# Sixteen attention heads in four 32-row groups instead of 128-row tiles, in a fused cross-attention and expert kernel

## The chip, the cores and the metric

The kernel runs on one core of one Trainium2 chip. The metric is the device time of one execution in microseconds (us). Three runs of the kernel before gave 341.8 us as the median, 339.16 the lowest and 343.62 the highest. The profile is of one further execution.

## The reference

For 8 batches of 256 rows and 128 columns: a layer norm, a cross-attention of 16 heads (8 columns each) against a context of 256 rows, a residual; a second layer norm, a mixture of 8 experts (two chosen per row, hidden size 256) and a second residual.

```python
x = x + mha(_layernorm(x), ctx, ctx, Wq, bq, Wk, bk, Wv, bv, Wo, bo)
# mha, per head:  softmax(Q @ K.T / sqrt(8)) @ V, then @ Wo + bo
# ffn:  probs = softmax(x @ Wr + br); the top 2 are kept as weights cw
#       h = relu(x @ W1[e] + b1[e]);  y = h @ W2[e] + b2[e];  out = sum_e cw[e] * y
x = x + ffn(_layernorm(x), Wr, br, W1, b1, W2, b2)
```

## The kernel before

**Precision.** The scores and the experts' products are made from two-part numbers: a value is split into `hi` and `lo` of type fp32r, which TensorE multiplies in one pass, and the products of the parts are added. For the experts these are three matmuls into one bank. For the scores the parts are stacked along the contraction, so that one matmul adds all products. Four parts of 8 columns make 32 rows, and two further rows hold the negated row maximum (its `hi` and `lo`) against rows of ones in `Ks`, so that the exponent needs no subtraction.

**Where the heads lie.** `Qs` and `Ks` are `[128, 16 heads, 256]`, two of each, one per parity of the batch. All heads use the same rows: rows 0 to 31 are the parts, rows 32 and 33 the maximum, the rest of `Qs` is zero. Each matmul on them loads and multiplies all 128 rows.

**Stacking.** The rows are moved by DMA from `q_hi`, `q_lo`, `k_hi`, `k_lo` (128 partitions: 16 heads by 8), by SyncE's queue (`stack`, L341 on): for each half of the heads eight transfers of 64 KB (L360) and, from the third batch on, one of `zero_rows` (L363), which clears the old maximum. A further one (`shift`, L370) brings in the new maximum. With two buffers a half may be overwritten only when the scores of the batch two earlier have been read: `sp.wait_ge(s_ready, scores)`.

**Stages.** Five batches are in work at once. In step i, batch i is normalised and projected (a), i-1 gets its row maxima (m: scores at L936 into `turn_bank`, VectorE's maximum at L684), i-2 its probabilities (bb: scores again at L912 into `s_bank`, ScalarE's exponential at L526, then the values at L893), i-3 the output projection and the routing (cc), and i-4 the experts (dd). So there are twelve steps, 0 to 11, and one (OPENING) between 0 and 1 in which batch 1 is projected. Steps 4 to 7 are a loop of two turns with two steps each, with waits against registers; the others are written out. Batches m, bb and dd are all live in steps 4 to 8, which are called full steps below.

**Slots.** A step has 16 slots and a tail. In a slot of a full step TensorE does, in this order: two score matmuls of bb (L912), three of the second expert layer (`down`, L876, from slot 4), three of the first (`hidden`, L866, from slot 3), two score matmuls of m (L936), then in some slots one small use of the bank `misc` (transposes, projections, routing; `SLOT_OF` says which slot) and in slots 5, 6, 8, 10, 12 and 13 eight instructions of the values (L893). Slot 8 also has the experts' bias (L922), a matmul of 8 rows. The tail has the rest of the experts' tiles, values and transposes. VectorE follows with one maximum and one gate (L623) a slot, ScalarE with one exponential and one split (L504), GpSimd with the other half of the split (L446). Before the maxima's scores of slots 0 and 8 TensorE waits for the stacking of that half:

```python
if s % HG == 0:
    pe.wait_ge(stacked[m.par][s // HG], 16 * stack_dmas(m))
```

Of the kernel before, what the change touches and what calls it, by code (L numbers as in the profile page):

```python
# [4 lines left out]
F32 = mybir.dt.float32  # L5
# [7 lines left out]
H, DK = 16, 8  # L13
# [5 lines left out]
SHIFT_ROW = 4 * DK  # L19
# [29 lines left out]
PARTS_DMAS = 8  # L49
# [4 lines left out]
class Batch:  # L54


    def __init__(self, t, c):
        self.t, self.c = t, c
        self.n = 2 * t + c
        self.par = c % 2  # L60

    def back(self, lag):
        return Batch(self.t, self.c - lag)

    def live(self):
        return not isinstance(self.n, int) or 0 <= self.n < B


def stack_dmas(b):


    return (PARTS_DMAS + 1) * (b.t + b.c // 2) + PARTS_DMAS


def slots_of(i):

    if not isinstance(i.n, int) or i.n == B:
        return SLOT_OF
# [3 lines left out]
def stages(i):  # L82

    a, *later = (i.back(lag) for lag in (LAG_A, LAG_M, LAG_B, LAG_C, LAG_D))
    if isinstance(i.n, int) and i.n == OPENING:
        a = Batch(0, 1)
    elif isinstance(i.n, int) and i.n == 1:
        a = Batch(0, OPENING)
# [3 lines left out]
def head_of(n):  # L92

    g, j, c = n // HG, n // 4 % 2, n % 4
    return g * HG + c * 2 + j


def wait_alone(eng, semaphore, value):


    if not isinstance(value, int):
        value = eng.to_reg(value)
        eng.wait_ge(semaphore, 1)
    eng.wait_ge(semaphore, value)


def steps(eng, one_step):

    first, last = LAG_D, B
    for c in range(first):  # L110
        one_step(Batch(0, c))
        if c == 0:
            one_step(Batch(0, OPENING))
    with eng.Fori(first // 2, last // 2) as t:
        one_step(Batch(t, 0))
        one_step(Batch(t, 1))
    for c in range(last, STEPS):
        one_step(Batch(0, c))


def xattn_moe(nc, x, ctx_in, Wq, bq, Wk, bk, Wv, bv, Wo, bo, Wr, br, W1, b1, W2, b2, out):
    es = ExitStack()
    with es:
# [24 lines left out]
        negm_parts = sb("negm_parts", [P, 2, NT, 2, HG], F32R)  # L148
        shift_rows = sb("shift_rows", [2 * HG, 2, S], F32R)
        zero_rows = sb("zero_rows", [2 * HG, S])  # L150
# [40 lines left out]
        wk = sb("wk", [P, D])  # L191
        wv = sb("wv", [P, D])
        wo = sb("wo", [P, D])
        wr = sb("wr", [P, E])
        bq_c = sb("bq_c", [P, 1])
        bk_c = sb("bk_c", [P, 1])
# [38 lines left out]
        q_rows_ready = sem("q_rows_ready")  # L235
        k_rows_ready = sem("k_rows_ready")
# [5 lines left out]
        setup_bias2 = sem("setup_bias2")  # L242
        stat_ready = [sem("ln1_stat_ready"), sem("ln2_stat_ready")]
# [777 lines left out]
```

## Time and profile before

| what | value |
|---|---|
| median of three runs | 341.8 us |
| span of the profiled execution | 337.2 us |
| TensorE matmul busy | 276.8 us, 82% |
| VectorE busy | 207.2 us, 61% |
| ScalarE busy | 176.5 us, 52% |
| GpSimd busy | 152.7 us, 45% |
| mean granted TensorE clock | 0.954 |
| DMA | 16655 packets, 23.26 MB |

The profiled execution is given by its span, 337.2 us, from the first to the last instruction; no other time of it is shown. Busy matmuls are pipelined and overlap, so that starts of instructions say more than durations: from one start to the next is what a matmul costs in a row of them.

### The profile page before, as it was taken

The page shows a single profiled execution, that of the slowest core. Times are in us where ns is not written, and L with a number is a line of the kernel's source. Part 1 is how long each engine was busy: PE and PEld are TensorE (multiplying, and loading weights), DVE is VectorE, ACT ScalarE, POOL GpSimd, SP SyncE. Part 2 cuts the span into 40 slices and gives each one's busy share as a digit, 9 for nine tenths or more (in the row PEclk, how much of TensorE's full clock was granted, in tenths as well). Part 3 has the DMA queues.
Part 4 walks back from the last instruction along what each step waited for, and adds up shares of the span by engine and source line. Part 5 has one row for each costly group of instructions (what it writes and reads, how often), then busy time and mean ns, then how long its engine had stood idle before and what let it go on. Part 6 is the DMA issues. An engine that isn't in the chain of part 4 may idle for free.

```text
span 337.2 us, 6591 instructions
## 1 busy us (share of the span) xinstructions
PE 276.8 (82%) x2128; PEld 219.8 (65%) x2128; DVE 207.2 (61%) x546; ACT 176.5 (52%) x403; POOL 152.7 (45%) x257
## 2 busy tenths in 40 slices
PE   1249969677689995999599979998699998986795
PEld 1136646455487775888398758876687876765784
DVE  5707747548468763887278657876479745346552
ACT  3260246465447752675357654775265576634542
POOL 6665017113217550646227541764053455447674
PEclk9999979999979996999879997999599999999999
DMA  6853423511620155005520163016400300300300
GB/s 177 287 95 81 57 27 51 76 26 34 178 65 0 33 158 100 3 3 137 106 47 0 32 182 75 0 32 164 78 1 3 128 18 2 122 21 0 125 17 16
DMA packets 16655, 23.26 MB, mean 69 GB/s; under 512 B 2544, under 2 KB 14200, under 8 KB 16376
## 3 DMA queue, kind: packets, MB, share of 16 engines
q1 hardware_dynamic: 14200, 14.51, 20.6%
q10 hardware_dynamic: 2432, 8.46, 7.5%
q8 instruction: 13, 0.21, 0.3%
q14 instruction: 10, 0.08, 0.1%
HBM read 13.00 MB, written 1.11 MB: 42 GB/s over the span
## 4 chain that ended last, share of the span: by engine, by line
PE 55%; DMA 18%; SPq 9%; DVE 7%; ACT 5%; issue 3%; POOL 2%; ACTq 0%; POOLq 0%; DVEq 0%
DMA Qs<-zero_rows 11%; PE s_bank L912 9%; PE turn_bank L866 9%; PE y_bank L876 8%; PE turn_bank L936 8%; SPq L360 8%; PE o_bank L893 7%; PE misc L777 5%; DMA c_cur<-in_ctx_dram 3%; DVE g_t L623 2%; PE misc L823 2%; DMA Ks<-k_lo 2%; PE y_bank L922 1%; SPq L370 1%; PE y_bank L945 1%
## 5 line engine op out<-in xcount | busy, mean ns | idle before, releaser
L446 POOL TENSOR_TENSOR g_lo<-g_t,g_hi 128x256 fp32r<-128x256 f32 x128 | 92.9, 736 | 128.4 <-ACT g_hi L504 127.9
L684 DVE TENSOR_REDUCE negm<-turn_bank 128x2 f32<-128x512 f32 x128 | 86.2, 685 | 50.3 <-PE turn_bank L936 49.9
L526 ACT ACTIVATE probs<-s_bank 128x512 f32<-128x512 f32 x128 | 74.7, 591 | 46.0 <-PE s_bank L912 40.6
L623 DVE SCALAR_TENSOR_TENSOR g_t<-turn_bank,b_neg,cw_b 128x256 f32<-128x256 f32 x128 | 60.6, 480 | 49.7 <-PE turn_bank L866 46.7
L504 ACT ACTIVATE g_hi<-g_t 128x256 fp32r<-128x256 f32 x128 | 53.1, 417 | 65.5 <-DVE g_t L623 64.9
L936 PE MATMUL turn_bank<-Ks,Qs 128*128 128x256 f32 x256 | 59.7, 324 | 21.5 <-DMA Qs<-zero_rows 17.8
L912 PE MATMUL s_bank<-Qs,Ks 128*128 128x256 f32 x256 | 64.7, 337 | 1.4 <-DMA Qs<-shift_rows 1.2
L936 PEld LDWEIGHTS turn_bank<-Ks,Qs 128*128 128x128 f32 x256 | 45.1, 218 | 27.5 <-issue 16.8
L912 PEld LDWEIGHTS s_bank<-Qs,Ks 128*128 128x128 f32 x256 | 42.4, 207 | 23.7 <-issue 19.0
L893 PE MATMUL o_bank<-probs,v_pad 128*32 128x256 f32 x512 | 41.3, 395 | 0.9 <-ACT probs L526 0.9
L866 PE MATMUL turn_bank<-x2T_hi,w_hi 128*128 128x256 f32 x128 | 38.0, 297 | 0.6 <-DVE g_t L623 0.6
L876 PE MATMUL y_bank<-g_hi,w_lo 128*128 128x256 f32 x128 | 37.6, 294 | 0.4 <-issue 0.2
L866 PE MATMUL turn_bank<-x2T_lo,w_hi 128*128 128x256 f32 x128 | 36.4, 284 | 0.0
L866 PE MATMUL turn_bank<-x2T_hi,w_lo 128*128 128x256 f32 x128 | 36.4, 284 | 0.0
L876 PE MATMUL y_bank<-g_lo,w_hi 128*128 128x256 f32 x128 | 36.2, 283 | 0.0
L876 PE MATMUL y_bank<-g_hi,w_hi 128*128 128x256 f32 x128 | 36.0, 281 | 0.0
L866 PEld LDWEIGHTS turn_bank<-x2T_hi,w_hi 128*128 128x128 f32 x128 | 25.0, 195 | 4.1 <-issue 3.9
L876 PEld LDWEIGHTS y_bank<-g_hi,w_lo 128*128 128x128 f32 x128 | 24.4, 190 | 1.6 <-POOL g_lo L446 1.2
L866 PEld LDWEIGHTS turn_bank<-x2T_lo,w_hi 128*128 128x128 f32 x128 | 25.1, 196 | 0.0
L866 PEld LDWEIGHTS turn_bank<-x2T_hi,w_lo 128*128 128x128 f32 x128 | 24.7, 193 | 0.0
L876 PEld LDWEIGHTS y_bank<-g_hi,w_hi 128*128 128x128 f32 x128 | 24.4, 191 | 0.0
L876 PEld LDWEIGHTS y_bank<-g_lo,w_hi 128*128 128x128 f32 x128 | 24.1, 188 | 0.0
(101 smaller groups left out, 328.9 us busy)
## 6 DMA issues: line engine op xcount, KB each, us to landing
cw_b<-cw_scratch ACTq DMA_DIRECT2D x8, 768.0 KB, 6.4
cw_b<-in_L_ffn_W_dram SPq DMA_DIRECT2D x2, 1024.0 KB, 7.4
Qs<-q_hi SPq DMA_DIRECT2D x32, 64.0 KB
Ks<-k_hi SPq DMA_DIRECT2D x32, 64.0 KB
Qs<-q_lo SPq DMA_DIRECT2D x32, 64.0 KB
Ks<-k_lo SPq DMA_DIRECT2D x32, 64.0 KB
cw_b<-cw_scratch ACTq DMA_DIRECT2D x8, 256.0 KB, 3.6
c_cur<-in_ctx_dram SPq DMA_DIRECT2D x8, 128.0 KB, 4.0
```

The costliest lines, as they stand in the source:

```text
L360: sp.dma_start(dst[b.par][DK * r:DK * (r + 1), heads, :].bitcast(F32), src[rows, b.par, :].bitcast(F32)).then_inc(stacked[b.par][g], 16)
L446: pool.tensor_tensor(g_lo[:, n % G_BUFS, :], g_t[:, n % G_BUFS, :], g_hi[:, n % G_BUFS, :].bitcast(F32), ALU.subtract).then_inc(g_lo_ready, 1)
L504: act.activation(g_hi[:, n % G_BUFS, :], g_t[:, n % G_BUFS, :], ACT.Copy).then_inc(g_hi_ready, 1)
L526: act.activation(probs[:, s % P_BUFS, :, :], s_bank[s % 2][:, :, :], ACT.Exp, scale=EXP_SCALE).then_inc(p_ready, 1)
L623: dve.scalar_tensor_tensor(g_t[:, n % G_BUFS, :], hidden_bank(n, m.live()), b1_neg[:, n:n + 1], cw_b[:, b.par, n // 2, :], op0=ALU.max, op ...
L684: dve.tensor_reduce(negm[:, m.par, :, s], scores_bank(s, dd.live()), AX.X, ALU.max, negate=True)\
L777: return pe.transpose(dst, src, ident[0:src.shape[0], 0:src.shape[0]])
L866: last = pe.matmul(z, w[:, n, :], xT[:, b.par, :], start=k == 0, stop=k == 2)
L876: last = pe.matmul(y_bank[:, 0:S], w[:, n, :], g[:, n % G_BUFS, :], start=n == 0 and k == 0, stop=n == TILES - 1 and k == 2)
L893: last = pe.matmul(o_bank[32 * c:32 * c + 32, g, :], v_pad[:, b.par, k, head_of(n), :], probs[:, n % P_BUFS, k, :], start=j == 0 and k == ...
L912: last = pe.matmul(s_bank[s % 2][:, k, :], Ks[bb.par][:, h, k * P:(k + 1) * P], Qs[bb.par][:, h, :], start=True, stop=True)
L936: last = pe.matmul(scores[:, t, :], Qs[m.par][:, s, t * P:(t + 1) * P], Ks[m.par][:, s, :], start=True, stop=True)
```

## The change

**Layout.** `Qs` and `Ks` become `[128, 4, 256]`, four of each (`QK_BUFS = 4`, buffer `n % 4`). Head h lies in the 32 rows from 32 * (h // 4), at place h % 4. In a group of 32 rows, row 4d + part holds column d of part 0 to 3; rows 3 and 19 of each group hold the negated maximum's two parts (part 3 of `Qs` is zero elsewhere, of `Ks` all ones). The product of the two `lo` parts is dropped. So each score matmul has 32 rows instead of 128, and starts at row 0, 32, 64 or 96.

**Stacking.** For a batch there are seven transfers: one that zeroes part 3 (128 KB, 32 partitions) ahead of everything, and six of 128 KB for all heads at once. The wait ahead of them is for the scores of the batch four earlier. TensorE waits once, at slot 0, for all seven. Both shift transfers come after the stacking in SyncE's queue.

**To make the rows lie so**, the columns of Wq and Wk and the two biases are put in another order on the chip at the start (`regroup`: two copies on VectorE for each weight, two on GpSimd for a permuted identity, one small fp32 matmul for the biases and one ScalarE copy).

**Order of heads.** `head_of` and `maxima_head` choose heads such that in each slot bb's scores and m's scores use different groups (0 and 1, or 2 and 3), while m's scores of a slot and bb's of the next use the same group. The order of the matmuls in a slot is the same as before.

**Steps.** The loop is gone: all steps are written out, with waits on constants.

The core of the diff:

```diff
-SHIFT_ROW = 4 * DK
+QK_BUFS = 4
+STACK_DMAS = 7
 def stack_dmas(b):
-    return (PARTS_DMAS + 1) * (b.t + b.c // 2) + PARTS_DMAS
+    return STACK_DMAS * (b.n // QK_BUFS + 1)
 def head_of(n):
-    g, j, c = n // HG, n // 4 % 2, n % 4
+    g, j, c = n // HG, n // 4 % 2, (0, 2, 1, 3)[n % 4]
     return g * HG + c * 2 + j
+def tile_of(h):
+    group = h // 4
+    return h % 4, slice(32 * group, 32 * group + 32)
+def maxima_head(s):
+    return s // HG * HG + s // 2 % 4 + 4 * (1 - s % 2)
+def regroup(eng, dst, src):
+    for g in range(2):
+        cols = slice(HG * DK * g, HG * DK * (g + 1))
+        last = eng.tensor_copy(dst[:, cols].rearrange("p (b d q) -> p b d q", b=2, d=DK),
+                               src[:, cols].rearrange("p (d b q) -> p b d q", d=DK, b=2))
+    return last
...
-        Qs = [sb(f"Qs{n}", [P, H, S], F32R) for n in range(2)]
-        Ks = [sb(f"Ks{n}", [P, H, S], F32R) for n in range(2)]
+        Qs = [sb(f"Qs{n}", [P, H // 4, S], F32R) for n in range(QK_BUFS)]
+        Ks = [sb(f"Ks{n}", [P, H // 4, S], F32R) for n in range(QK_BUFS)]
...
+            def stack(b):
+                if b.n >= QK_BUFS:
+                    sp.wait_ge(s_ready, H * (b.n - QK_BUFS + 1))
+                else:
+                    sp.wait_ge(q_rows_ready, b.n + 1)
+                    sp.wait_ge(k_rows_ready, b.n + 1)
...
+                sp.dma_start(Qs[b.buf][3::4, :, :].bitcast(F32), zero_rows[:, :, :]).then_inc(stacked[b.buf], 16)
+                sp.wait_ge(qk_hi_ready, 2 * b.n + 2)
+                for part, dst, src in ((0, Qs, q_hi), (0, Ks, k_hi), (1, Qs, q_hi), (2, Ks, k_hi),
+                                       (2, Qs, q_lo), (1, Ks, k_lo)):
+                    if part == 2 and src is q_lo:
+                        sp.wait_ge(qk_lo_ready, 2 * b.n + 2)
+                    sp.dma_start(dst[b.buf][part::4, :, :].bitcast(F32), src[:, b.par, :].bitcast(F32))\
+                      .then_inc(stacked[b.buf], 16)
...
-                            last = pe.matmul(s_bank[s % 2][:, k, :], Ks[bb.par][:, h, k * P:(k + 1) * P],
-                                             Qs[bb.par][:, h, :], start=True, stop=True)
+                            last = pe.matmul(s_bank[s % 2][:, t, :], Ks[bb.buf][rows, quad, t * P:(t + 1) * P],
+                                             Qs[bb.buf][rows, quad, :], start=True, stop=True)
...
-                            last = pe.matmul(scores[:, t, :], Qs[m.par][:, s, t * P:(t + 1) * P],
-                                             Ks[m.par][:, s, :], start=True, stop=True)
+                            last = pe.matmul(scores[:, t, :], Qs[m.buf][rows, quad, t * P:(t + 1) * P],
+                                             Ks[m.buf][rows, quad, :], start=True, stop=True)
```

SyncE's queue in a full step of the kernel before, the ten transfers of the second half of the heads, which follow nine for the first half and its shift:

```order
L360 DMA Qs<-q_hi 8x8x256
L360 DMA Ks<-k_hi 8x8x256
L360 DMA Qs<-q_hi 8x8x256
L360 DMA Ks<-k_hi 8x8x256
L360 DMA Qs<-q_lo 8x8x256
L360 DMA Ks<-k_lo 8x8x256
L360 DMA Qs<-q_lo 8x8x256
L360 DMA Ks<-k_lo 8x8x256
L363 DMA Qs<-zero_rows 2x8x256
L370 DMA Qs<-shift_rows 2x8x256
```

The same queue in a full step of the changed kernel, from the context load to the two shift transfers:

```order
L388 DMA c_cur<-in_ctx_dram 128x256
L367 DMA Qs<-zero_rows 32x1024
L373 DMA Qs<-q_hi 32x4x256
L373 DMA Ks<-k_hi 32x4x256
L373 DMA Qs<-q_hi 32x4x256
L373 DMA Ks<-k_hi 32x4x256
L373 DMA Qs<-q_lo 32x4x256
L373 DMA Ks<-k_lo 32x4x256
L379 DMA Qs<-shift_rows 4x4x256 x2
```

Before, a batch had twenty transfers in this queue, in two lots; now it has nine, and the zeroing is the first of them and no longer the last.

TensorE in slot 7 of a full step of the changed kernel and at the start of slot 8, where L923 and L949 are the score matmuls of 32 rows (the listing gives columns of the output, not rows of the contraction), L887 and L877 the experts, L906 the values and L787 a transpose:

```order
L923 MATMUL s_bank<-Qs,Ks 128x256 x2
L887 MATMUL y_bank<-g_hi,w_lo 128x256
L887 MATMUL y_bank<-g_hi,w_hi 128x256
L887 MATMUL y_bank<-g_lo,w_hi 128x256
L877 MATMUL turn_bank<-x2T_hi,w_hi 128x256
L877 MATMUL turn_bank<-x2T_lo,w_hi 128x256
L877 MATMUL turn_bank<-x2T_hi,w_lo 128x256
L949 MATMUL turn_bank<-Ks,Qs 128x256 x2
L787 MATMUL misc<-ident,x2n 128x128 x2
L923 MATMUL s_bank<-Qs,Ks 128x256 x2
```

It is the row order of the kernel before, so nothing moved; what differs is that the first, the eighth and the last line now address 32 rows and the lines between them 128.

## Rows read from the trace of the kernel before

**Rows 1.** The page: busy us of each engine, share of the span, instructions.
```profile
PE 276.8 (82%) x2128; PEld 219.8 (65%) x2128; DVE 207.2 (61%) x546; ACT 176.5 (52%) x403; POOL 152.7 (45%) x257
```

**Rows 2.** The waits of TensorE: engine, line, waited for; us in total, times, longest.
```profile
PE turn_bank L936 <- DMA Qs<-zero_rows: 17.8, 6, 4.2
...
PE misc L777 <- DMA c_cur<-in_ctx_dram: 4.2, 2, 2.7
...
PE s_bank L912 <- DMA Qs<-shift_rows: 1.2, 1, 1.2
```

**Rows 3.** The chain of work at the end of step 4: start, us, what.
```profile
121.73 8.43 DMA Qs<-zero_rows
...
130.28 0.79 PE turn_bank L936 x2
```

**Rows 4.** Stretches: window, us; busy us of each engine (instructions); granted clock, DMA share, GB/s.
```profile
98.00:126.00 28.00, 27.84 (x243) 22.40 (x241) 21.45 (x62) 18.57 (x46) 16.66 (x28) 1.00 0.23 57
...
270.00:298.00 28.00, 25.60 (x219) 19.60 (x222) 12.36 (x41) 18.33 (x42) 14.17 (x22) 1.00 0.13 44
```

**Rows 5.** Stretches around the stalls at the step boundaries, the same columns.
```profile
128.50:135.30 6.80, 5.02 (x24) 5.03 (x24) 3.42 (x7) 1.84 (x4) 0.00 (x0) 0.50 0.48 104
94.40:97.80 3.40, 3.40 (x18) 3.40 (x18) 2.86 (x5) 1.69 (x3) 0.00 (x0) 0.50 0.37 102
```

**Rows 6.** Timeline of TensorE, a slot without values: start us, us, instruction.
```profile
119.36 0.40 PE L912 MATMUL s_bank<-Qs,Ks 128*128 128x256 f32 x2
119.60 0.28 PE L876 MATMUL y_bank<-g_hi,w_lo 128*128 128x256 f32 x1
...
120.31 0.40 PE L936 MATMUL turn_bank<-Ks,Qs 128*128 128x256 f32 x2
```

**Rows 7.** Timeline of TensorE (PEld: its weight loads) around the 8-row bias matmul.
```profile
143.09 0.28 PE L866 MATMUL turn_bank<-x2T_hi,w_lo 128*128 128x256 f32 x1
143.30 0.69 PE L922 MATMUL y_bank<-cwT,bias 8*128 8x256 f32 x2
143.92 0.51 PE L936 MATMUL turn_bank<-Ks,Qs 128*128 128x256 f32 x2
...
143.30 0.29 PEld L922 LDWEIGHTS y_bank<-cwT,bias 8*128 8x128 f32 x2
```

**Rows 8.** Timeline of TensorE: a pair in fp32 over the full array.
```profile
148.19 0.59 PE L823 MATMUL misc<-inT,wq 128*128 128x256 f32 x2
148.62 0.59 PE L823 MATMUL misc<-inT,wk 128*128 128x256 f32 x2
```

**Rows 9.** Timeline of TensorE around the values, which have 32 columns of weights.
```profile
137.91 0.40 PE L936 MATMUL turn_bank<-Ks,Qs 128*128 128x256 f32 x2
138.24 0.64 PE L893 MATMUL o_bank<-probs,v_pad 128*32 128x256 f32 x8
138.81 0.51 PE L912 MATMUL s_bank<-Qs,Ks 128*128 128x256 f32 x2
```

**Rows 10.** The costliest groups of the other engines: busy us, mean ns; idle before.
```profile
L684 DVE TENSOR_REDUCE negm<-turn_bank 128x2 f32<-128x512 f32 x128 | 86.2, 685 | 50.3 <-PE turn_bank L936 49.9
L526 ACT ACTIVATE probs<-s_bank 128x512 f32<-128x512 f32 x128 | 74.7, 591 | 46.0 <-PE s_bank L912 40.6
L623 DVE SCALAR_TENSOR_TENSOR g_t<-turn_bank,b_neg,cw_b 128x256 f32<-128x256 f32 x128 | 60.6, 480 | 49.7 <-PE turn_bank L866 46.7
L504 ACT ACTIVATE g_hi<-g_t 128x256 fp32r<-128x256 f32 x128 | 53.1, 417 | 65.5 <-DVE g_t L623 64.9
```

**Rows 11.** Timeline of step 5: a projection's split on GpSimd, and the first stacking transfer.
```profile
150.92 0.69 SPq L360 DMA_DIRECT2D Qs<-q_hi  x1
...
153.37 0.74 POOL L471 TENSOR_TENSOR k_lo<-k_whole,k_hi 128x256 fp32r<-128x256 f32 x1
```

**Rows 12.** Timeline of the start: first stacking transfer, and the last of its first half.
```profile
12.09 0.80 SPq L360 DMA_DIRECT2D Qs<-q_hi  x1
...
16.89 0.61 SPq L360 DMA_DIRECT2D Ks<-k_lo  x1
```

More of the change, by code:

```diff
@@ L84, in stages, with steps @@
     a, *later = (i.back(lag) for lag in (LAG_A, LAG_M, LAG_B, LAG_C, LAG_D))
[L85 to L88, printed above, removed]
+    if i.n == OPENING:
+        a = Batch(1)
+    elif i.n == 1:
+        a = Batch(OPENING)
     return a, *later
 def head_of(n):
-    g, j, c = n // HG, n // 4 % 2, n % 4
+    g, j, c = n // HG, n // 4 % 2, (0, 2, 1, 3)[n % 4]
     return g * HG + c * 2 + j
[L98 to L111, printed above, removed]
-        if c == 0:
[L113 to L118, printed above, removed]
+def tile_of(h):
[9 more added lines that the diff above has]
+    return last
+def steps(one_step):
+    for c in range(STEPS):
+        one_step(Batch(c))
+        if c == 0:
+            one_step(Batch(OPENING))
 def xattn_moe(nc, x, ctx_in, Wq, bq, Wk, bk, Wv, bv, Wo, bo, Wr, br, W1, b1, W2, b2, out):
@@ L257, in xattn_moe @@
         v_ready = sem("v_ready")
-        stacked = [[sem(f"stacked{par}{g}") for g in range(2)] for par in range(2)]
+        stacked = [sem(f"stacked{buf}") for buf in range(QK_BUFS)]
         m_ready = sem("m_ready")
@@ L463, in one_step @@
                         inverse_root(cc, 1)
-                    if s == at["ln1_out"] and isinstance(i.n, int) and i.n == OPENING:
-                        query_rows(1)
-                        pool.memset(zero_rows[:, :], 0.0)
+                    if s == at["ln1_out"] and i.n == OPENING:
+                        for n in range(1, QK_BUFS):
+                            query_rows(n)
                         pool.memset(b1_cols[:, :, :], 0.0).then_inc(const_ready, 1)
@@ L489, in _ @@
             pool.wait_ge(const_ready, 1)
-            steps(pool, one_step)
+            steps(one_step)
         @block.scalar
@@ L742, in one_step @@
                                       x_batch(dd), ALU.add).then_inc(out_ready, 1)
-                if static and i.n == OPENING:
-                    key_rows(1)
+                if i.n == OPENING:
+                    for n in range(1, QK_BUFS):
+                        key_rows(n)
                     dve.memset(v_pad[:, :, :, :, :], 0.0).then_inc(v_zero, 1)
@@ L974, in one_step @@
                     last.then_inc(out_ps, 1)
-            pe.wait_ge(ident_step, 2)
-            steps(pe, one_step)
+            pe.wait_ge(ident_step, 3)
+            pe.wait_ge(wqk_loaded, 16 * LOADS_QK)
+            pe.matmul(y_bank[:, 0:2], ident_grouped[:, :], bqk_in[:, :], start=True, stop=True).then_inc(bqk_ps, 1)
+            steps(one_step)
 _INS = ['x', 'ctx_1024', 'L0_xattn_Wq', 'L0_xattn_bq', 'L0_xattn_Wk', 'L0_xattn_bk', 'L0_xattn_Wv', 'L0_xattn_bv',
```

202 lines of the change are left out of this document (96 added, 106 removed).

## The prediction, made before the changed kernel was run

> **What bounds the kernel now.** I read the page first: TensorE is busy 82% of the span, VectorE 61%, the others about half [rows 1]. Then the stretches by stage. In step 4, from 98 to 126 us, TensorE is busy 27.84 of 28.00 us at the full clock (1.00 granted, 2.4 GHz), VectorE 21.45 [rows 4]: from slot 4 of a full step to its end TensorE is the bound, and whatever is added to its row of matmuls is added to the time. The waits name what interrupts it: 17.8 us in six waits for the last stacking transfer, `zero_rows`, at slot 0 of steps 3 to 8, once 1.2 us for the maxima's rows, and 4.2 us in two waits for the context (steps 2 and 3) [rows 2]. The chain at the end of step 4 shows why: the zeroing is issued at 121.73, lands after 8.43 us, and only then, at 130.28, does the next scores' matmul start [rows 3]. It is the ninth of a lot of transfers of 64 KB, and that lot may not start before slot 7's scores have been read. Around each such wait the granted clock is 0.50 (1.2 GHz) [rows 5]. In slots 0 to 3 there are few matmuls, and the maxima on VectorE (685 ns each, [rows 10]) and the chain through the output projection set the pace.
>
> **What the change takes away.**
> - *The stacking waits.* SyncE now issues nine transfers a batch and not twenty, and with four buffers none waits for scores of the step at hand. In step 5 the first could start at 150.92 as now, the last `lo` part is computed by 153.37 + 0.74 = 154.11 [rows 11], and the last two transfers are issued by 154.11 + 2 x 0.61 = 155.3 (by 156.6 if one of twice the bytes takes twice the issue). Slot 0 of the next step comes 8 us after 155. A landing as slow as the 8.43 us of [rows 3] would just reach it, and that one stood behind nine of its own lot where these stand behind four. I take the waits as gone: 17.8 + 1.2 = **19.0 us**; if each of the five left 2 us, 10 us less.
> - *The context waits*, 4.2 us: the load is queued behind fewer transfers. No other long wait of those two steps stands beside it, so I take four fifths, 3.4 us (0 to 4.2).
> - *The half clock after the waits.* In the stretch 128.50 to 135.30, 5.02 us of matmuls run at half clock, so 2.5 us at most are to be won; VectorE has 3.42 us to do in it, which leaves at most 5.02 - 3.42 = 1.6 [rows 5]. Three steps have such a long stretch, two a short one (3.40 against 2.86 on VectorE, at most 0.5). I take 3 x 1.1 + 2 x 0.2 = 3.7 us (0 to 5.8).
> - *The loop.* Its two turns' branches and registers: no row prices them; they can't be more than the part of a stretch like step 4's in which TensorE isn't busy, 0.16 us of 28 [rows 4], unless they hide in a stacking wait. I take 0.5 us (0 to 1).
> - *The start.* The stacking's first half was issued from 12.09 to 16.89 + 0.61 = 17.5 [rows 12]; now six transfers carry the whole batch. Fewer issues, but twice the bytes have to land before slot 0 of step 1: I count nothing (2 us either way). The permutations lie beside the loads of weights, VectorE's memsets become shorter by more than they cost.
>
> Together 19.0 + 3.4 + 3.7 + 0.5 = **26.6 us** less.
>
> **What the change adds.** The score matmuls now use 32 of the array's rows, those between them all 128. The trace has one matmul of the sort, the bias in slot 8 with 8 rows. In a row of full matmuls the starts are 0.12 us apart [rows 6]. From the last full one (143.09) to the bias it is 0.21 us, 0.09 more, and the pair behind the bias takes 0.51 us where a pair in the row takes 0.40 [rows 6, 7]: its first matmul stands 0.11 us for its own weights, which in the row are loaded under the matmul before. So a switch costs 0.09 us until it may start and 0.11 us of bare weight load, **0.20 us**. A second way gives the same. From 143.09 to 143.92 are 0.83 us. The bias is fp32 in two passes, which cost 148.62 - 148.19 = 0.43 us for the full array [rows 8]; 0.83 - 0.12 - 0.43 = 0.28 = two starts late by 0.09 and one bare load. The values, 32 columns wide, show it too: 138.24 - 137.91 = 0.33 for a pair that takes 0.24, then 0.51 for the pair behind them [rows 9].
>
> Row by row through TensorE's order, with the score matmuls and the bias as one mode, the values as another and the rest as a third, the changed order has 59 changes of mode in a full step where the old had 18 (or 19): two a slot from slot 4 on, less those that slot 8 saves since bias and scores now agree, and one or two at each use of `misc` between scores. That is 40 more in step 4, 41 in steps 5 to 7, 38 in step 8: 201. The new ones all lead to a matmul with 128 columns of weights. 201 x 0.20 = 40 us. Of each step's 41 about six lie in slots 0 to 3, where VectorE covers part; I take off 0.6 us a step, 3 us: **37 us**. Step 9 (no maxima) has 21 more. Its slots without values are paced by ScalarE (591 + 417 = 1.01 us, [rows 10]) against 8 x 0.12 = 0.94 on TensorE, so that nearly all counts, and TensorE is busy 25.60 of 28.00 us there [rows 4]: 3 of 4.2 us. Steps 1 to 3 have 25 more, 5 us, but TensorE has long gaps: 2 us. Together **42 us** more, with 0.09 a switch 19, with none 0.
>
> A matmul of 32 rows is itself taken as costly as one of 128: the bias with 8 rows streamed its 256 columns in the time of the full array (above). Nor do two of different groups stand next to each other anywhere that TensorE is the bound, since six full matmuls lie between bb's and m's scores of a slot, and m's and the next slot's use the same group.
>
> The Trainium skill says the same of the direction (TensorEngine Tiling (Array Packing), Key Properties): changing the tiling mode drains the array, changing the tile alone does not. It gives no price; by the trace it is 0.20 us.
>
> **Forecast.** Span 337.2 - 26.6 + 42 = 352.6. The median of the runs is 341.8, 4.6 above that span, so I add 4.6: **357 us**, 4.5% slower. The bounds of the single terms (start 2, waits 4, switches in the covered slots 4) give 349 to 367 around it.
>
> **Rivals.**
> 1. *The switch is hidden or cheap* (other side). It works if the weights of a 32-row matmul are fetched under the full matmul before it, its rows being free for that; then only the start or nothing is lost. For it: the bias and the values are fp32 with two passes, no single-pass pair of 32 rows is in the trace, and the bias follows a semaphore wait. Against it: both pairs *behind* a switch are single-pass fp32r and show the bare load. At 0 a switch: 341.8 - 26.6 = 315 us. At 0.09: 315 + 19 = 334. The point from which it decides is 26.6 / (42 / 0.20) = 0.13 us a switch: below it the change gains. I give 7% to none, 11% to half.
> 2. *No look-ahead within a group.* The second matmul of each pair has the same 32 rows as the first, and would wait for bare weights each time. Full step: 32 x 0.11 = 3.5 us, five of them 17.6, step 9 1.8: 357 + 19 = 376 us. Against it: both weight loads of the bias together take 0.29 us from 143.30, so the second ran under the first matmul [rows 7]. 7%. The Trainium skill states such a rule (TensorE: Matmul & The Clock Gate, Part 3, The mechanism): a weight load overlaps running matmuls only when the row group differs. By that rule the time is this rival's; the trace of the bias and of the full-array rows disagrees.
> 3. *The clock.* With 0.4 us of bare time in a slot, the granted clock could fall to 0.50 in full steps. VectorE's 1.17 us a slot covers little; 28 us of matmuls a step would double: far above 400. Against it: the clock is 1.00 through the value slots with their bare parts. 3%.
> 4. *The waits stay* although the switches come, through a late landing: 357 + 19 = 376. 4%.
>
> **How the numbers follow.** Forecast 68%, rivals 7 + 11 + 7 + 3 + 4. The range 340 to 371 takes in the forecast with its bounds and, below, prices of a switch from 0.12 us on; outside lie rival 1 (18%) and most of 2 to 4, with what prices between are worth inside, about 2 in 10 after that. Two per cent is what a measurement of this kernel tells from no change: 335 to 348.6. Faster: the 7% and half of the 11%, 12%. Same: the other half and the low end of the forecast, 13%. Slower: 75%.
>
> **What would show it.** Right: no wait of TensorE for a stacking transfer and clock 1.00 from step 4 to 9; plain slots of 1.18 + 0.40 = 1.58 us; the pair of scores at 0.51 us where it was 0.40; idle of the weight load before each scores' line; full steps of about 39 us. Wrong: slots of 1.2 us (rival 1), 1.8 us (rival 2), waits for `Ks<-k_lo` (rival 4). The forecast fails if the price of a switch in single pass is not the 0.20 us of these rows, since 201 of them rest on it.

## The result, and the profile after

| | before | changed |
|---|---|---|
| median of the runs, us | 340.5 (338.6 to 343.6, 4 runs) | 375.2 (367.2, 383.1, 385.0, 367.3) |
| ratio | | 1.083 (95% interval 1.074 to 1.092), slower |
| span of the profiled execution, us | 337.2 | 365.4 |
| instructions on TensorE | 2128 | 2130 |

The change makes the kernel 8.3% slower. The ratio leaves out the two runs near 384, which the comparison counts as disturbed, but here they are the kernel's own doing, and the reason is part of the answer. The profiled execution is one of the two near 367. Against the 341.8 us that the forecast started from, 1.083 is 370.2 us, just inside the range (340 to 371); the median of all four runs, 375.2, is above it.

The page of the changed kernel, busy us of each engine, share of the span and instructions, then the granted clock of TensorE in 40 slices, and the chain of waits by engine:

```profile
span 365.4 us, 5853 instructions
PE 332.3 (91%) x2130; PEld 226.9 (62%) x2130; DVE 214.9 (59%) x550; ACT 179.3 (49%) x404; POOL 150.5 (41%) x259
...
PEclk9999999996599999999999999999955599999999
...
PE 79%; DVE 8%; ACT 5%; issue 3%; POOL 2%; DMA 2%; POOLq 0%; DVEq 0%
```

Against [rows 1] the work of the other engines has changed little (VectorE, the most, is busy 7.7 us longer); TensorE is busy 55.5 us longer with two instructions more. The clock falls in slices 10 and 11 and again for some three slices from 263 us on.

The waits of TensorE after: engine, line, waited for; us in total, times, longest.

```profile
PE misc L787 <- issue: 6.6, 2, 6.2
PE y_bank L992 <- DMA bqk_in<-in_L_xattn_bk_dram: 5.4, 1, 5.4
PE misc L787 <- DVE cw L677: 4.2, 3, 1.8
PE y_bank L787 <- ACT yT L591: 2.7, 7, 1.2
```

No stacking transfer and no context load is left among them; in [rows 2] they made 23.2 us. What SyncE does in step 5 (start us, us, instruction):

```profile
159.46 0.58 SPq L373 DMA_DIRECT2D Qs<-q_hi  x1
...
163.46 0.60 SPq L373 DMA_DIRECT2D Ks<-k_lo  x1
165.35 9.00 SPq L379 DMA_DIRECT2D Qs<-shift_rows  x2
```

The last `lo` part goes out at 163.46, the next step's slot 0 begins at 173.93. The page's DMA issues (KB each, median us from issue to landing) say how fast they now land. The one that TensorE waited for in [rows 3] took 8.43 us:

```profile
Qs<-q_hi SPq DMA_DIRECT2D x16, 128.0 KB, 2.1
...
Qs<-zero_rows SPq DMA_DIRECT2D x8, 128.0 KB, 2.5
```

Slots 6 and 7 of step 6 on TensorE, the engine that sets the pace there (start us, us, instruction; a row with x2 is a pair):

```profile
183.23 0.28 PE L877 MATMUL turn_bank<-x2T_hi,w_lo 128*128 128x256 f32 x1
183.44 0.49 PE L949 MATMUL turn_bank<-Ks,Qs 32*128 32x256 f32 x2
183.86 0.64 PE L906 MATMUL o_bank<-probs,v_pad 128*32 128x256 f32 x8
184.43 0.50 PE L923 MATMUL s_bank<-Qs,Ks 32*128 32x256 f32 x2
184.86 0.39 PE L887 MATMUL y_bank<-g_hi,w_lo 128*128 128x256 f32 x1
185.08 0.28 PE L887 MATMUL y_bank<-g_hi,w_hi 128*128 128x256 f32 x1
```

The last full matmul starts at 183.23, the pair of 32 rows at 183.44: 0.21 us where full matmuls stand 0.12 apart [rows 6]. The pair takes 0.49 or 0.50 us where it took 0.40. The full matmul behind the pair, 184.86, takes 0.39 instead of 0.28. So both the step into the 32 rows and the step out of them cost 0.09 + 0.11 us: the price taken from the bias and the values in the old trace. Slot 14, without values, went from 1.28 to 1.66 us.

Where the 28.2 us of span came from, by the starts of `s_bank`'s matmuls in both traces:

```
                                  before    after     difference   my terms
start and steps 1 to 3             90.6      99.7        +9.2        -2.5
  of it up to the first maxima     23.9      20.4        -3.5
steps 4 to 8                      180.4     196.6       +16.2       +14.9
step 9 and the end                 66.3      69.1        +2.8        +3.0
sum                               337.2     365.4       +28.2       +15.4
```

The last column is the forecast's. In the first row stand the context waits (3.4) and step 3's stacking wait (1.1 of the 17.8) against 2 for switches, in the second the other 17.9 us of stacking waits, 3.7 for half clock and 0.5 for the loop, 22.1 together, against 37 for switches. The full steps one by one, slot 0 to the next slot 0, with the reference that the first experiment supplies (the new layout with all 128 rows):

```
step                    4       5       6       7       8
before               34.97   37.58   36.77   34.72   36.33
changed              37.14   37.05   37.05   37.05   48.31
changed, 128 rows    30.84   30.80   30.81   30.83   30.27
```

Steps 4 to 7 of the change are together only 4.3 us slower than before. Step 8 is 12 us slower by itself. Two stretches of the changed kernel, one of full steps at their usual pace and one within step 8 (window, us; busy us of PE, PEld, DVE, ACT, POOL with instructions; granted clock, DMA share, GB/s):

```profile
248.50:262.50 14.00, 14.00 (x97) 9.80 (x93) 10.56 (x24) 8.51 (x19) 5.54 (x10) 1.00 0.04 12
264.00:293.00 29.00, 29.00 (x121) 21.23 (x117) 11.92 (x34) 8.47 (x18) 5.83 (x9) 0.50 0.09 37
```

TensorE is busy for all of both stretches. In the second it does 4.2 matmuls a us, in the first 6.9, and the granted clock is 0.50 (1.2 GHz). The trace records the fall at 263.2 and the return at 293.9, and nothing waited before the fall.

Steps 1 to 3 hide a longer time of the same sort. The page's clock row shows 9s there, but the first recorded change is at 82.3 us, and before it the row can't be relied on: matmuls of full height and one kind in a row start 0.21 us apart from 20 to 72 us (70.03, 70.24 and 70.45, for one), where at the full clock they stand 0.12 apart or less. The kernel before has the full clock from 32.9 us, but for 46.6 to 50.0. The changed kernel is at half of it up to 99.3, but for 82.3 to 85.7. The mean clock that is given for a run is blind to the same stretch.

### The profile page after: what moved, and what is told of

The parts are those of the page before. It is cut to its first block, busy times and chain, and to the rows that moved or that the text cites. A ratio compares the mean times of both kernels' runs of the same rounds, so it can differ in the third digit from the quotient of the medians.

```text
span 365.4 us, 5853 instructions
## 1 busy us (share of the span) xinstructions
PE 332.3 (91%) x2130; PEld 226.9 (62%) x2130; DVE 214.9 (59%) x550; ACT 179.3 (49%) x404; POOL 150.5 (41%) x259
## 4 chain that ended last, share of the span: by engine, by line
PE 79%; DVE 8%; ACT 5%; issue 3%; POOL 2%; DMA 2%; POOLq 0%; DVEq 0%
PE y_bank L887 15%; PE s_bank L923 14%; PE turn_bank L877 12%; PE o_bank L906 11%; PE turn_bank L949 10%; PE misc L787 6%; PE misc L834 3%; DVE negm L690 2%; PE misc L840 2%; DVE g_t L630 2%; PE misc L815 2%; PE y_bank L959 1%; ACT g_hi L508 1%; DVE negm_parts L621 1%; PE y_bank L933 1%
## 5 line engine op out<-in xcount | busy, mean ns | idle before, releaser
L949 PE MATMUL turn_bank<-Ks,Qs 32*128 32x256 f32 x256 | 72.0, 388 | 0.4 <-DVE negm L690 0.4
L923 PE MATMUL s_bank<-Qs,Ks 32*128 32x256 f32 x256 | 67.7, 365 | 0.7 <-ACT probs L530 0.4
L923 PEld LDWEIGHTS s_bank<-Qs,Ks 32*128 32x128 f32 x256 | 43.5, 219 | 38.5 <-issue 27.0
L949 PEld LDWEIGHTS turn_bank<-Ks,Qs 32*128 32x128 f32 x256 | 46.3, 234 | 13.2 <-issue 2.9
L906 PE MATMUL o_bank<-probs,v_pad 128*32 128x256 f32 x512 | 49.2, 462 | 1.4 <-ACT probs L530 1.4
L887 PE MATMUL y_bank<-g_hi,w_lo 128*128 128x256 f32 x128 | 46.9, 366 | 0.4 <-issue 0.2
L877 PE MATMUL turn_bank<-x2T_hi,w_hi 128*128 128x256 f32 x128 | 39.3, 307 | 0.6 <-DVE g_t L630 0.6
L877 PE MATMUL turn_bank<-x2T_lo,w_hi 128*128 128x256 f32 x128 | 37.4, 292 | 0.0
L877 PE MATMUL turn_bank<-x2T_hi,w_lo 128*128 128x256 f32 x128 | 37.3, 292 | 0.0
L887 PE MATMUL y_bank<-g_hi,w_hi 128*128 128x256 f32 x128 | 37.3, 291 | 0.0
L887 PE MATMUL y_bank<-g_lo,w_hi 128*128 128x256 f32 x128 | 37.3, 291 | 0.0
L887 PEld LDWEIGHTS y_bank<-g_hi,w_lo 128*128 128x128 f32 x128 | 25.1, 196 | 11.9 <-issue 1.7
L877 PEld LDWEIGHTS turn_bank<-x2T_hi,w_hi 128*128 128x128 f32 x128 | 25.9, 202 | 5.4 <-issue 4.5
L877 PEld LDWEIGHTS turn_bank<-x2T_lo,w_hi 128*128 128x128 f32 x128 | 25.9, 202 | 0.0
L877 PEld LDWEIGHTS turn_bank<-x2T_hi,w_lo 128*128 128x128 f32 x128 | 25.7, 201 | 0.0
L887 PEld LDWEIGHTS y_bank<-g_hi,w_hi 128*128 128x128 f32 x128 | 25.6, 200 | 0.0
L887 PEld LDWEIGHTS y_bank<-g_lo,w_hi 128*128 128x128 f32 x128 | 25.5, 199 | 0.0
```

The lines of the kernel that those rows point to most:

```text
L877: last = pe.matmul(z, w[:, n, :], xT[:, b.par, :], start=k == 0, stop=k == 2)
L887: last = pe.matmul(y_bank[:, 0:S], w[:, n, :], g[:, n % G_BUFS, :], start=n == 0 and k == 0, stop=n == TILES - 1 and k == 2)
L906: last = pe.matmul(o_bank[cols, g, :], v_pad[:, b.par, k, head, :], probs[:, n % P_BUFS, k, :], start=j == 0 and k == 0, stop=j == 1 and k ...
L923: last = pe.matmul(s_bank[s % 2][:, t, :], Ks[bb.buf][rows, quad, t * P:(t + 1) * P], Qs[bb.buf][rows, quad, :], start=True, stop=True)
L949: last = pe.matmul(scores[:, t, :], Qs[m.buf][rows, quad, t * P:(t + 1) * P], Ks[m.buf][rows, quad, :], start=True, stop=True)
```

## The experiments

The rival causes after the result were: **A**, mode switches at 0.20 us; **B**, the height of the score matmuls lets the clock fall, beside the switches; **C**, bare time on TensorE lets it fall, whatever the rows; **D**, the new layout, its transfers and the written-out steps cost something themselves.

**1. The new layout with matmuls of all 128 rows** (`full_rows`). It leaves the masking of the other heads out, so that scores add four heads, and the rows of the maximum go to an unused tile; buffers, transfers, order and number of matmuls stay.

```diff
 def tile_of(h):
-    return h % 4, slice(32 * group, 32 * group + 32)
+    return h % 4, slice(0, 128)
```

> The changed kernel, but each score matmul takes all 128 rows of its place (four heads added up), and the shift transfers write to an unused tile, so that the maximum is not in the exponent: the four-buffer stacking with matmuls of full height, for its time alone. Theory (the change's loss is 201 switches of 0.20 us in steps 4 to 8 and the half clock in steps 1 to 3 and 8, and both come from the height of the score matmuls): no weight load stands bare beside the scores, steps 4 to 7 fall from 37.05 us to 37.05 - 41 x 0.20 = 28.9, or to VectorE's floor of about 30; steps 1 to 3 lose at least the 12.7 us they had gained, step 8 is like steps 4 to 7; together 367 - 13 - 28 - 18 = about 308 us, 305 to 318. Rival (the half clock comes from something else in the changed program, its gaps or its transfers): the clock is still half until about 80 us and the time is 325 or more. Rival (the wider transfers or the four buffers cost something themselves): above 341.

Measured: 304.2 to 307.5 us, median 304.7, ratio to before 0.909 (0.901 to 0.916). One stretch in a full step (columns as above):

```profile
113.50:144.20 30.70, 30.47 (x263) 24.90 (x262) 24.26 (x67) 20.93 (x51) 16.60 (x29) 1.00 0.26 76
```

and the only wait for a transfer of the stacking or the shift among its waits:

```profile
PE s_bank L923 <- DMA sink<-shift_rows: 0.5, 1, 0.5
```

So D falls: layout, buffers, seven transfers and the written-out steps together are worth 32.5 us (337.25, the runs of before beside it, less 304.7), and everything that the change loses against this, some 70 us by the medians, comes from using 32 rows. A full step is 30.81 us here and 37.05 with 32 rows at the same clock: the new switches cost 6.24 us a step, 0.15 each of the 41. By slots (us; the new ones are counted in the order of both traces):

```
slot                0-3    4     5     6     7     8     9    10    11    12    13    14    15
128 rows           3.09  1.94  1.93  1.95  1.43  3.09  1.64  2.78  1.42  1.92  2.17  1.28  6.19
32 rows            3.44  2.41  2.32  2.33  2.12  3.06  2.34  3.38  2.07  2.32  2.64  1.66  6.94
new switches          6     4     2     2     4     1     4     3     4     2     3     2     4
us each            0.06  0.12  0.20  0.19  0.17     -  0.18  0.20  0.16  0.20  0.16  0.19  0.19
```

Where TensorE bounds, the price is 0.16 to 0.20. Slots 0 to 3 and 4 cover two thirds and two fifths of it, and slot 8 did not grow. There the bias and m's scores start together (TensorE's timeline of the changed kernel, step 7):

```profile
224.93 0.48 PE L933 MATMUL y_bank<-cwT,bias 8*128 8x256 f32 x1
224.94 0.50 PE L949 MATMUL turn_bank<-Ks,Qs 32*128 32x256 f32 x2
```

**2. The old kernel with matmuls of 64 rows** (`before_64_rows`), which leaves out half of the old layout's 128 rows in each score.

```diff
-    Ks[bb.par][:, h, k * P:(k + 1) * P], Qs[bb.par][:, h, :]
+    Ks[bb.par][0:64, h, k * P:(k + 1) * P], Qs[bb.par][0:64, h, :]
```

(and m's pair in the same way)

> The kernel before, with nothing changed but that each score matmul takes rows 0 to 63 instead of 0 to 127 (rows 34 to 127 of Qs are zero). Theory of the switch: the same 41 more changes of mode in a full step, slots without values go from 1.18 to 1.58 us, slots 4 to 15 of five steps grow by 7 us each, of which the stacking wait (2.4 to 4.2 us) gives back some 1.6; with step 9 about +30 us: 370 us. If the lower height also keeps the clock at half in steps 1 to 3, another 10 us: 380. Rival (a switch between 64 and 128 rows costs nothing, it is only the 32-row groups or the new layout): 341 us within 2%.

Measured: 429.2 to 447.9 us, median 443.3: far above. TensorE in its step 6, at the full clock:

```profile
228.98 0.28 PE L866 MATMUL turn_bank<-x2T_hi,w_lo 128*128 128x256 f32 x1
229.19 0.50 PE L936 MATMUL turn_bank<-Ks,Qs 64*128 64x256 f32 x2
229.61 0.64 PE L893 MATMUL o_bank<-probs,v_pad 128*32 128x256 f32 x8
230.18 0.50 PE L912 MATMUL s_bank<-Qs,Ks 64*128 64x256 f32 x2
230.61 0.39 PE L876 MATMUL y_bank<-g_hi,w_lo 128*128 128x256 f32 x1
```

The same 0.21 and 0.50 us, with twice the rows and without the new layout: A is right about slots at the full clock. Its slot 8 is 3.50 us, 0.4 more than with 128 rows: here bias and scores share rows and the overlap seen there is gone. The miss is the clock. The trace's record of it:

```
us          until 110.1   113.5-151.1   151.1-185.2   185.2-215.9   215.9-260.3   260.3-318.3
clock          0.50           0.50          1.00          0.50          1.00          0.50
```

(1.00 from 110.1 to 113.5; the first entry is by the starts of matmuls.) Its full steps last 56.01, 51.69, 38.09, 64.37 and 36.54 us. Height below 128 and the changes of mode that it makes, in a kernel that never had the new layout, bring the clock down.

**3. 128 rows in steps 1 to 3 only** (`full_rows_early`), 32 rows from step 4 on; the masking is left out in those three steps, and the rows of the maximum go to an unused tile in all.

```diff
 quad, rows = tile_of(head_of(s))
+if not dd.live():
+    rows = slice(0, 128)
```

(and in the same way behind `tile_of(maxima_head(s))`)

> The changed kernel with score matmuls of 128 rows in steps 1 to 3 alone (where no experts run), of 32 rows from step 4 on; the scores of those steps add four heads and the shift goes to an unused tile. Theory (the height of the score matmuls keeps the clock at half until 82 us): the clock is full from about 30 to 35 us as in the kernel before, steps 1 to 3 take 79.3 - 12 to 15 = 65 to 67 us, steps 4 to 7 stay at 37.05, and step 8 may still drop to half clock: 352 to 356 us with it, 341 to 345 without. Rival (gaps or something else keep the clock low): steps 1 to 3 stay near 79 us and the time at 367.

Measured: 337.7, 376.4, 383.5, 391.8 us. Step 4 starts at 82.5 us and not 99.7: the first part is right. In the same place of step 1, the changed kernel and this one, TensorE's timeline:

```profile
33.98 1.22 PE L840 MATMUL misc<-wv,inT 128*128 128x128 f32 x4
35.13 0.79 PE L949 MATMUL turn_bank<-Ks,Qs 32*128 32x256 f32 x2
35.85 1.02 PE L959 MATMUL y_bank<-cw_b,b_cols 128*8 128x128 f32 x4
```

```profile
33.84 0.73 PE L841 MATMUL misc<-wv,inT 128*128 128x128 f32 x4
34.33 0.48 PE L954 MATMUL turn_bank<-Ks,Qs 128*128 128x256 f32 x2
34.74 0.60 PE L964 MATMUL y_bank<-cw_b,b_cols 128*8 128x128 f32 x4
```

The first row of each is the same four matmuls of full height: 1.22 us against 0.73. The trace of this run records the full clock from 23.7 to 30.5 us and from 33.9 to 85.1. The instructions and their order are the same; what differs is the scores' height, the changes of mode that go with it (38 more in steps 1 to 3, counted in the order of both traces), and the numbers in the scores. The numbers aren't it: experiment 8 has the right ones, and the full clock from 23.5 to 30.4 us and from 37.2 on. So in steps 1 to 3 the low rows decide the clock; no run tells there whether by their height (B) or by the changes of mode. The second part missed: in steps 4, 5 and 7 of the profiled run the clock fell for 34.1 us each, and only the run of 337.7, whose mean clock was 0.987, escaped. A kernel that starts at the full clock isn't safe from a later fall. The run of 337.7 says one thing more: with the clock full, 32 rows from step 4 on take as long as the kernel before (337.25).

**4. bb's and m's scores side by side** (`side_by_side`): matmul by matmul in turn, each of a different row group. It computes all of the reference.

```diff
     for t in range(NT):
+        if bb.live(): pe.matmul(s_bank[s % 2][:, t, :], ...)
         if m.live():  pe.matmul(scores[:, t, :], ...)
```

(placed after the `y_bank` and `turn_bank` matmuls of the slot; bb's pair is gone from the slot's head)

> The changed kernel with the two score matmuls of bb moved from the slot's start to beside those of m, one of each in turn, so that neighbours are in different groups of rows. Theory of the switch: 16 fewer changes of mode in a full step (43 for 59), 3.2 us; if neighbours of different groups also run at the same time, up to 0.24 us a slot more, 3 us a step. Steps 4 to 7 go from 37.05 to 31 to 34 us. The clock is left as it was (half until 82 us and in step 8): 367 - 5 x (3.2 to 6) = 337 to 351 us. Rival (the switches overlap with something and are not what the slot waits for): steps of 37 us, 367 us. If fewer rows at work lower the clock further, a full step shows half clock and the time exceeds 360.

Measured: 320.3 to 324.3 us, median 323.7, ratio 0.964 (0.958 to 0.969): faster than before, and better than expected. TensorE's timeline:

```profile
180.91 0.28 PE L877 MATMUL turn_bank<-x2T_hi,w_lo 128*128 128x256 f32 x1
181.11 0.38 PE L944 MATMUL s_bank<-Qs,Ks 32*128 32x256 f32 x1
181.11 0.38 PE L950 MATMUL turn_bank<-Ks,Qs 32*128 32x256 f32 x1
181.33 0.27 PE L944 MATMUL s_bank<-Qs,Ks 32*128 32x256 f32 x1
181.34 0.27 PE L950 MATMUL turn_bank<-Ks,Qs 32*128 32x256 f32 x1
```

The two of one `t` start at the same moment: two groups of rows work at once, and four matmuls take about the time of one pair. Full steps are 31.03 us at the full clock. The Trainium skill says that different tiles can load weights and multiply in parallel (TensorEngine Tiling (Array Packing), Key Properties); the starts of 181.11 and 181.11 agree.

**5. What the simultaneous running is worth** (`same_group`): as in experiment 4, but m's head is taken from bb's group.

```diff
-    return s // HG * HG + s // 2 % 4 + 4 * (1 - s % 2)
+    return s // HG * HG + s // 2 % 4 + 4 * (s % 2)
```

> The kernel with bb's and m's score matmuls side by side, but with the heads chosen so that both of a slot use the same group of rows: as many changes of mode, nothing that could run at the same time. Theory (side by side gains in two ways, 16 fewer switches a step and two matmuls at once): the second part goes, some 0.23 us in each of the 13 slots that TensorE bounds: full steps of 34 us instead of 31.03, the whole 323.7 + 5 x 3 + 1 = 340 us, 335 to 345. Rival (all of the gain was the switches): steps of 31 us, 324 us.

Measured: 344.9 to 348.6, median 345.1, ratio 1.028 (1.020 to 1.036); full steps 34.07 us. In the trace the matmuls start one after the other:

```profile
153.05 0.38 PE L944 MATMUL s_bank<-Qs,Ks 32*128 32x256 f32 x1
153.27 0.28 PE L950 MATMUL turn_bank<-Ks,Qs 32*128 32x256 f32 x1
...
153.39 0.28 PE L944 MATMUL s_bank<-Qs,Ks 32*128 32x256 f32 x1
153.51 0.27 PE L950 MATMUL turn_bank<-Ks,Qs 32*128 32x256 f32 x1
```

So of the 6.0 us a step between the change (37.05) and `side_by_side` (31.03), 3.0 are switches saved (59 changes of mode down to 43, 0.19 each) and 3.0 are two groups at once. The split is rough: in slots 4 to 15 alone it is 3.9 and 2.6, because slots 0 to 3 take 3.44 us in the change, 4.40 in `same_group` and 3.97 in `side_by_side`.

**6. Switches without low score matmuls** (`full_rows_switches`): experiment 1 with 18 small matmuls of 32 rows and 8 columns in each full step, 36 changes of mode.

```diff
+    pe.matmul(y_bank[:, S:S + 8], Ks[bb.buf][0:32, 0, 0:P], Qs[bb.buf][0:32, 0, 0:8], start=False, stop=False)
```

> The 128-row version (scores of four heads added, maxima left out of the exponent) with 18 small matmuls more in each of steps 4 to 8: 32 rows, 8 columns, into an unused part of a bank, so that 36 changes of mode stand in such a step. Price of a switch 0.20 us: a full step is 30.8 + 36 x 0.20 = 38.0 us, the whole 304.7 + 5 x 7.2 = 341 us at full clock (337 to 343 if a piece of it is covered). Theory A (it is the height of the score matmuls that lets the clock fall in steps 4 to 8): clock full throughout, 337 to 343 us in every run. Theory B (it is the bare time of the switches): stretches of half clock of about 30 us as in the changed kernel, runs spread over 350 to 400 us.

Measured: ten runs of 337.4 to 341.6, median 339.7, mean clock 0.977 to 0.994 in each. A stretch of a full step, and the timeline around one of the small matmuls:

```profile
120.90:158.30 37.40, 37.24 (x281) 29.11 (x280) 25.34 (x67) 21.32 (x51) 16.65 (x29) 1.00 0.21 62
```

```profile
133.18 0.48 PE L923 MATMUL s_bank<-Qs,Ks 128*128 128x256 f32 x2
133.59 0.27 PE L927 MATMUL y_bank<-Qs,Ks 32*128 32x8 f32 x1
133.79 0.39 PE L887 MATMUL y_bank<-g_hi,w_lo 128*128 128x256 f32 x1
```

Full steps (5 to 7) are 37.57 us where experiment 1 has 30.81: 6.76 us for 36 changes, 0.19 each, the price of A from another side. And with 54 changes of mode in a full step, nearly the 59 of the change, no run of ten shows a fall like the change's: they lie within 4.2 us of each other, where one such fall costs some 14. C falls as far as 54 changes go.

**7. The change once more** (`again`), unchanged, to see whether step 8's clock belongs to step 8.

> The changed kernel once more, unchanged, to see how its granted clock varies from run to run. If where the clock falls is a matter of the run, the runs spread again over some 367 to 385 us with mean clocks of 0.86 to 0.94, and the half clock until about 80 us is in each profile; if it is fixed by the program, all are alike at 367.

Measured: 366.0, 379.1, 383.4, 389.5. In the profiled run the clock fell in steps 5 and 7, and steps 4, 6 and 8 ran at their full pace (37.36, 37.06, 35.51). One stretch of each (columns as above):

```profile
99.00:130.00 31.00, 30.84 (x224) 21.32 (x223) 21.02 (x58) 17.19 (x42) 15.67 (x27) 1.00 0.20 61
145.70:179.80 34.10, 34.10 (x142) 23.54 (x134) 12.56 (x38) 11.71 (x26) 9.26 (x13) 0.50 0.16 56
```

The fall isn't tied to an instruction; how often it comes in an execution makes the spread from 366 to 389, about 14 us for each fall (51.67 less 37.05). The first steps differ too: here the clock rises to full at 53.5 us for the first time, not at 82.3, and step 4 starts at 92.97, not at 99.74. None of the eight runs of the change was free of loss: the lowest is 366.0, and 367.2 less the 12.8 us that its fall in step 8 cost would be 354.4, an estimate.

**8. Full rows without wrong heads** (`sparse_queries`): keys stay in the four groups, queries get a place for every head in which only the head's own 32 rows are filled and the others stay zero; all score matmuls read 128 rows. Three buffers, 15 transfers and 4 small zeroing ones a batch. It computes all of the reference.

```diff
-    Ks[bb.buf][rows, quad, t * P:(t + 1) * P], Qs[bb.buf][rows, quad, :]
+    Ks[bb.buf][:, h % 4, t * P:(t + 1) * P], Qs[bb.buf][:, h, :]
```

(and m's pair in the same way)

> The reference's whole computation. Ks stays as in the change (four heads in four groups of 32 rows, a quarter of the columns), Qs is again one place for each head, in which only the head's own group of 32 rows is filled and the rest is zero; three buffers of each. So each score matmul has 128 rows, no mode changes, and the zero rows take out the other three heads. The Q transfers become four of 32 KB for each part (15 transfers and 4 small zeroings a batch, in two halves). Theory (the new buffering is worth its waits, the height of the matmuls costs the rest): steps 4 to 8 like those of the 128-row look, 30.8 us, clock full from about 30 us; the start is 3 us later since the first half needs nine issues of 0.6 us: 305 to 311 us. Rival (the transfers in smaller pieces land too late again): waits of TensorE for them of 1 to 3 us a step, 315 to 325 us.

Measured: 306.6 to 310.9 in six runs, median 308.0, ratio 0.916 (0.910 to 0.922); every run is below every run of the kernel before beside it (334.9 to 347.0). Its page, a full step, and its one wait for a transfer of the stacking or the shift:

```profile
PE 264.8 (86%) x2130; PEld 208.3 (68%) x2130; DVE 209.2 (68%) x549; ACT 175.9 (57%) x404; POOL 156.7 (51%) x258
```

```profile
117.50:148.30 30.80, 30.57 (x263) 24.99 (x263) 24.26 (x67) 21.01 (x52) 16.68 (x29) 1.00 0.25 73
```

```profile
PE s_bank L945 <- DMA Qs<-shift_rows: 1.7, 1, 1.7
```

This version beats both kernels: it keeps what the change gains, has the 18 switches of before and none more, and no low clock from 37.2 us on. Zeros in `Qs` do what the row group was for, `Qs` being the moving operand in bb's matmuls and the weights in m's.

Not tried: the written-out steps alone (forecast 0.5 us), and what exactly the chip weighs when it lowers the clock in steps 4 to 8.

## Why the forecast held in direction and missed in size

The direction held, but only half of the mechanism that I gave is shown. Experiments 1, 2, 5 and 6 show the switches and their price. That they outweigh what the change gains is not shown. From step 4 on they cost 30.2 us in the full steps (below) and 2.7 after them (69.1 against the 66.4 of experiment 1), 33 in all, and the new layout gives back 32.5. At the full clock the two nearly cancel: experiment 3's run without a fall takes 337.7 us, the kernel before 337.25. That run has no new switches in steps 1 to 3; the 38 there would be worth at most 38 x 0.20 = 7.6 us, an estimate from the price above. The 8.3% come for the most part from the half clock, to which I gave 3%: of the 28.2 us of span 12.8 are the fall in step 8, and at least 17.2 - 7.6 = 9.6 lie in the first steps (both below). I called the right direction on a sum that put the clock at nothing, and in that I was lucky.

The sum was too low by 28.2 - 15.4 = 12.8 us of span. Point by point:

- **The price of a switch: right.** 0.09 us until the start and 0.11 of bare weight load, as read from [rows 7, 9]; the added matmuls of experiment 6 give 0.19 as a mean, the slots that TensorE bounds 0.16 to 0.20.
- **How many of them count: too many in the full steps.** I charged 37 us for steps 4 to 8. At the full clock it is 4 x 6.24 + 5.24 (step 8: 35.51 in experiment 7 less 30.27) = 30.2 us. Of the 1.4 us a step between, slots 0 to 3 cover 0.3 more than I took off, slot 4 0.3, the later slots with four new ones 0.4 together, slot 13 0.1, and slot 8 gives 0.2. There I was wrong in a sentence: two matmuls of different groups do stand side by side where TensorE is the bound, the bias and m's scores. In steps 1 to 3 I counted 25 more switches; by the order of both traces they are 38.
- **The waits: gone, and worth more than their length.** For steps 4 to 8 I took 22.1 us; experiment 1 against before shows 180.4 - 153.6 = 26.8. The 17.9 us of waits went as forecast. Beside them another 8.9 us went, 1.8 a step, where I had 3.7 + 0.5. Step 5 shows where: its slots 1, 2 and 3 took 1.56, 1.00 and 1.77 us at the half clock behind the wait and 0.83, 0.56 and 1.13 in experiment 1. So TensorE's clock held them, not VectorE. My bound of 1.6 us for such a stretch, 5.02 of TensorE less 3.42 of VectorE [rows 5], took VectorE's busy time as what would remain. The same stretch without the wait is this one (113.5 to 116.5 us of experiment 1, columns as above), with TensorE and VectorE nearly full side by side, and part of VectorE's work moved behind it:

```profile
113.50:116.50 3.00, 3.00 (x26) 2.87 (x25) 2.67 (x6) 2.63 (x5) 0.34 (x1) 1.00 0.39 98
```

- **Late landings (rival 4): none.** 128 KB are issued in 0.6 us, as the 64 KB were (0.61, [rows 12]), and land in 2.1 us. (The transfer of 8.43 us in [rows 3] is of 16 KB, not 64, by the page of before: what was slow was its place behind the others, or something else that no run here separates, and not its size.)
- **The clock: the step that failed.** Rival 3 had the right idea, that bare or thin work lets the clock fall in full steps, but I gave it 3% and saw only one form of it, a clock low for good and "far above 400". What came is part of it: at half clock for most of steps 1 to 3, and for one stretch of 30.7 us in the profiled run (12.8 us lost; 48.31 against 35.51). My argument against it, that the clock holds through the value slots, speaks of bare time alone. Experiment 6 shows that bare time doesn't do it at 54 changes of mode; low scores, which no row of before could show since only the bias was low there, do, together with their 59. In the first steps the sum is 11.7 us off (+9.2 where I had -2.5): the low rows cost 17.2 us there (step 4 starts at 99.7 against the 82.5 of experiment 3) where I had 2 for switches, and the new layout gave 8.0 (90.6 less the 82.6 of experiment 1) where I had 4.5.
- **Two errors that hid each other.** Without the fall in step 8 the span would be 365.4 - 12.8 = 352.6, which is my forecast to the tenth. That is chance: steps 1 to 3 came out 11.7 us higher, steps 4 to 8 11.5 lower (16.2 - 12.8 = 3.4 where I had 14.9).
- **The 4.6 us on top of the span** were for the most part spread between runs: the run with a span of 365.4 took 367.2, 1.8 more.
- **Rival 2, no look-ahead within a group: wrong.** The weight loads of the change, as a view of their own:

```profile
183.44 0.29 PEld L949 LDWEIGHTS turn_bank<-Ks,Qs 32*128 32x128 f32 x2
183.86 0.16 PEld L906 LDWEIGHTS o_bank<-probs,v_pad 128*32 128x32 f32 x8
184.43 0.29 PEld L923 LDWEIGHTS s_bank<-Qs,Ks 32*128 32x128 f32 x2 [0.41 <-issue]
```

Both loads of a pair take 0.29 us from the pair's start, 0.19 to 0.20 us for one alone, so the second runs under the first matmul although the group is the same. The pair's 0.50 us is that of a full pair behind a switch (0.51, [rows 7]). By the rule of the Trainium skill that rival 2 named (TensorE: Matmul & The Clock Gate, Part 3, The mechanism), slot 14, with two pairs, would have grown by another 2 x 0.11 = 0.22 us; it is 1.66 us, and the trace disagrees with the rule.

- **Why the clock falls: partly open.** In steps 1 to 3 it is the low rows of the scores' matmuls (experiment 3 against the change), by their height or by the 38 changes of mode that they bring. In steps 4 to 8 falls are seen where scores are low *and* full steps have 59 changes of mode (the change, `again`, `full_rows_early`; with 64 rows `before_64_rows`), and none in `side_by_side` and `same_group` (32 rows, 43 changes) or in `full_rows_switches` (128 rows, 54 changes). So 32 rows with 43 changes weren't enough there, nor 54 changes at full height; no run tells whether it is the changes, the share of low matmuls in time, or both.

## What to carry to other kernels

Don't let matmuls of different height or width of tile alternate on TensorE: count the changes of mode in its order, price each at 0.16 to 0.20 us where TensorE is the bound, and either put those of one mode side by side in different row groups, where they run at once, or keep the full height with zeros in the operand. A layout change that lets transfers start a step earlier can still be worth 9% on its own; try it apart from the change in the matmuls. Where a change makes many matmuls low, ask what the clock will do: compare the starts of equal matmuls with the old trace, from the first step on, because the clock row and the mean clock are blind until the first recorded change. And when a forecast's sign comes out right, still ask which term made it: here the switches and the gain of the layout nearly cancelled, and the clock made the difference.

## What the runs showed of the hardware that was not expected

- TensorE can be busy 34.10 of 34.10 us and stand at 0.50 of its clock, with no wait ahead of it; between executions of one program the place changes and the time with it (366 to 389 us).
- With score matmuls of 32 or 64 rows in steps 1 to 3 the clock first rose to full at 82.3 us (the change), 53.5 (`again`, the same program), 104.8 (`same_group`) and 110.1 (64 rows); with 128 rows it did at 23.8 (`full_rows`).
- An 8-row fp32 matmul and a 32-row one of another group ran at the same time (224.93 and 224.94) without any change to their order.
- A stacking transfer of 128 KB, to every fourth of the 128 rows, costs the queue as much as one of 64 KB, and landed in 2.1 us (median) where the old `zero_rows` of [rows 3], of 16 KB and behind eight others, took 8.43.
